# A graph kernel's edge selections: place numbers in PSUM, degree selections in PSUM, and one operation per chunk in layer 1

## What was changed

The place numbers are copied (and converted to float32) from `IOTA` to PSUM bank 7 before the degree sums and before each of the four layers. `select` and `place` compare that copy with the edges' places, so one of their two inputs lies in PSUM and the other in SBUF. The degree selection `SELD` of layer 0 is written to PSUM bank 6 and read from there by `degrees_of`. In layer 1 the comparison and the weighting, two operations of 128x512 per group, become four of 128x128, each of which compares the place numbers with one edge place per partition and multiplies by one norm per partition.

```diff
--- before.py
+++ after.py
@@ -210,7 +210,8 @@
 
         SEL = [v[:, k * Q * P:(k + 1) * Q * P] for v, n in ((XIN, 3), (XT, 2)) for k in range(n)]
         SELX = XT[:, 2 * Q * P:3 * Q * P]
-        SELD, DEGS = XIN[:, 3 * Q * P:3 * Q * P + Q * W], XT[:, 3 * Q * P:3 * Q * P + Q * W]
+        DEGS = XT[:, 3 * Q * P:3 * Q * P + Q * W]
+        SELD, PLACES = PS[6][:, 0:Q * W], PS[7][:, 0:P]
         NS = len(SEL)
         assert NS > AHEAD
         META = WORK[:, 3 * U * D:3 * U * D + 2 * EC]
@@ -1328,7 +1329,7 @@
             def select(into, places):
 
                 return ve.tensor_tensor(
-                    by_window(into), IOTA[:, 0:W].rearrange("p (a n) -> p a n", a=1).to_broadcast([P, Q, W]),
+                    by_window(into), PLACES[:, 0:W].rearrange("p (a n) -> p a n", a=1).to_broadcast([P, Q, W]),
                     by_edge(places).to_broadcast([P, Q, W]), ALU.is_equal)
 
             def by_place(v):
@@ -1337,13 +1338,18 @@
             def place(into, places):
 
                 return ve.tensor_tensor(
-                    by_place(into), IOTA[:, :].rearrange("p (a n) -> p a n", a=1).to_broadcast([P, Q, P]),
+                    by_place(into), PLACES.rearrange("p (a n) -> p a n", a=1).to_broadcast([P, Q, P]),
                     by_edge(places).to_broadcast([P, Q, P]), ALU.is_equal)
 
             def weight_places(into, g):
 
                 return ve.tensor_tensor(by_place(into), by_place(into), by_edge(edges(NRM, g)).to_broadcast([P, Q, P]),
                                         ALU.mult)
+
+            def number_places():
+
+                step(ve.tensor_copy(PLACES, IOTA[:, :]))
+                settle()
 
             def degrees_of(into, chosen, first):
 
@@ -1452,6 +1458,7 @@
 
             def sum_weighted():
 
+                number_places()
                 for g in range(AHEAD):
                     load_window(g)
                     load_spots(g)
@@ -1502,12 +1509,15 @@
 
                 def choose(g):
                     if layer == 1:
-                        step(place(SEL[g % NS], edges(DST, g)))
-                        settle()
-                        weight_places(SEL[g % NS], g).then_inc(s_sel, 1)
+                        for j in range(Q):
+                            c = Q * g + j
+                            last = ve.tensor_scalar(SEL[g % NS][:, j * P:(j + 1) * P], PLACES, DST[:, c:c + 1],
+                                                    NRM[:, c:c + 1], ALU.is_equal, ALU.mult)
+                        last.then_inc(s_sel, 1)
                     else:
                         place(SEL[g % NS], edges(DST, g)).then_inc(s_sel, 1)
 
+                number_places()
                 for g in range(AHEAD):
                     load_spots(g)
                     choose(g)
```

## The program it belongs to

```python
def _gcn_layer(x, W, b, src, dst, norm, n_nodes):      # _L0_gnn_ref, layers 0 and 1
    xt = x @ W
    msg = xt[src] * norm[:, None]
    agg = jax.ops.segment_sum(msg, dst, num_segments=n_nodes)
    return jax.nn.relu(agg + b)
deg_out = jax.ops.segment_sum(edge_weight, src, num_segments=N_NODES)
deg_in = jax.ops.segment_sum(edge_weight, dst, num_segments=N_NODES)
norm = edge_weight * jax.lax.rsqrt(deg_out[src] * deg_in[dst] + EPS)
...
def gcn_conv(h, W, b):                                  # _L1_gnn_ref, layers 2 and 3
    m = (h @ W)[src] * norm[:, None]
    return jax.ops.segment_sum(m, dst, num_segments=n) + b
```

## Baseline

| | |
|---|---|
| time, median of 3 | 6182.85 us (6171.62 to 6189.11) |
| the profiled execution: time / span | 6184.17 us / 6182.5 us |
| busy: PE / DVE / ACT / POOL | 3914.6 / 2625.1 / 976.7 / 3505.0 us |
| chain that ended last | POOL 51%, PE 21%, issue 17%, DVE 5% |
| of the chain: the gathers, L521 | 50% of the span |
| `place` (L1339) | 832 operations, 343.3 + 223.6 us, 682 ns each |
| `weight_places` (L1345) | 208 operations, 87.6 + 56.8 us, 695 and 693 ns each |
| `select` (L1330) / `degrees_of` (L1350) | 208 each: 402 ns / 426 ns |
| `add_half` (L1361) | 1664 operations, 696.7 us, 419 ns each |
| gathers begun between 620 and 930 us (layer 0) | 244 in 310 us, 235.97 us busy |
| between 2170 and 2480 us (layer 1) | 236 in 310 us, 238.34 us busy |
| between 3410 and 3720 us (layer 2) | 238 in 310 us, 237.81 us busy |
| between 4960 and 5270 us (layer 3) | 238 in 310 us, 237.83 us busy |

### Profiler output for the unedited kernel

One profiled execution on the slowest core, in us unless ns is written; L12 is line 12 of the kernel. 1 busy time (PEld: TensorE's weight loads), 2 busy tenths in 40 slices (PEclk: granted clock), 3 DMA queues, 4 the chain that ended last, 5 costly groups with the idle time before them and its releaser, 6 DMA issues.

```text
span 6182.5 us, 49985 instructions
## 1 busy us (share of the span) xinstructions
PE 3914.6 (63%) x14813; PEld 2789.6 (45%) x14814; DVE 2625.1 (42%) x6504; ACT 976.7 (16%) x2804; POOL 3505.0 (57%) x3534
## 2 busy tenths in 40 slices
PE   5675656567555555588975555555655555574999
PEld 5654444345333333365653333333533333353666
DVE  6766555555444444433453322222422222243334
ACT  6813333334000000022220000000200000011221
POOL 0027777775777777700007777777377777743222
PEclk9987776667777777788987787887787777785999
DMA  2133333333333333300003333333333333325231
GB/s 62 45 90 105 105 105 105 105 105 104 101 99 100 99 100 100 100 8 21 0 22 113 99 101 100 102 103 101 91 102 100 102 101 100 102 60 172 61 97 49
DMA packets 275255, 546.84 MB, mean 88 GB/s; under 512 B 86114, under 2 KB 161107, under 8 KB 275009
## 3 DMA queue, kind: packets, MB, share of 16 engines
q0 software_dynamic: 168496, 457.67, 26.0%
q1 hardware_dynamic: 100246, 79.87, 4.2%
q10 hardware_dynamic: 6268, 6.40, 0.3%
HBM read 485.00 MB, written 61.69 MB: 88 GB/s over the span
## 4 chain that ended last, share of the span: by engine, by line
POOL 51%; PE 21%; issue 17%; DVE 5%; ACT 3%; DMA 2%; DVEq 1%; SPq 0%; POOLq 0%; ACTq 0%
POOL WORK L521 50%; PE PSA L889 4%; PE PSA L879 3%; PE PSA L821 3%; PE PSA L744 2%; DMA WORK<-tab,SRC 2%; ACT ACC L932 2%; PE PSA L829 2%; PE PSA L652 1%; PE PSA L658 1%; POOL slots_x L587 1%; PE PSA L761 1%; PE PSA L731 1%; PE PSA L794 1%; PE PSA L698 1%
## 5 line engine op out<-in xcount | busy, mean ns | idle before, releaser
L521 POOL DMA_INDIRECT WORK<-tab,SRC x3328 | 3304.5, 993 | 2118.6 <-issue 999.4
L698 PE MATMUL PSA<-WORK,XIN 128*128 128x256 f32 x4032 | 1481.1, 532 | 1224.4 <-DMA WORK<-tab,SRC 960.5
L698 PEld LDWEIGHTS PSA<-WORK,XIN 128*128 128x128 f32 x4032 | 1022.4, 266 | 1679.6 <-DMA WORK<-tab,SRC 1078.1
L1361 DVE TENSOR_TENSOR ACC<-ACC,PSA 64x256 f32 x1664 | 696.7, 419 | 2212.3 <-PE PSA L698 2194.1
L698 PE MATMUL PSA<-WORK,XT 128*128 128x256 f32 x2624 | 953.2, 526 | 723.6 <-DMA WORK<-tab,SRC 563.1
L698 PEld LDWEIGHTS PSA<-WORK,XT 128*128 128x128 f32 x2624 | 659.5, 263 | 1019.3 <-DMA WORK<-tab,SRC 694.6
L972 ACT ACTIVATE WORK<-PSA 128x256 f32<-128x256 f32 x147 | 55.1, 377 | 2252.8 <-PE PSA L731 2252.0
L1339 DVE TENSOR_TENSOR XIN<-IOTA,DST 128x512 f32<-128x512 int16 x504 | 343.3, 682 | 7.4 <-issue 6.6
L889 PE MATMUL PSA<-ACC,WORK 128*128 128x256 f32 (+1 forms) x1024 | 223.2, 380 | 6.1 <-ACT WORK L1120 6.1
L1339 DVE TENSOR_TENSOR XT<-IOTA,DST 128x512 f32<-128x512 int16 x328 | 223.6, 682 | 1.2 <-issue 1.2
L879 PE MATMUL PSA<-WORK,ACC 128*128 128x489 f32 (+1 forms) x512 | 213.7, 578 | 5.1 <-ACT WORK L1110 5.1
(11 more groups left out here) (257 smaller groups left out, 3245.5 us busy)
## 6 DMA issues: line engine op xcount, KB each, us to landing
WORK<-tab,SRC POOLq DMA_INDIRECT x3328, 2.8
ACC<-in_L_ffn_w SPq DMA_DIRECT2D x16, 1024.0 KB
tab<-WORK SPq DMA_DIRECT2D x98, 128.0 KB, 1.9
tab<-ACC SPq DMA_DIRECT2D x98, 128.0 KB, 1.8
slots_x<-FILL SPq DMA_DIRECT2D x4, 2080.0 KB, 22.3
ACC<-slots_x SPq DMA_DIRECT2D x8, 910.0 KB
before_y<-X SPq DMA_DIRECT2D x1, 6272.0 KB, 24.2
X<-in_x ACTq DMA_DIRECT2D x1, 6144.0 KB
```

Source lines behind the costliest of these rows:

```text
L521: po.indirect_dma_start(out=ROWS[c % (RS_ * Q)][:, 0:width], out_offset=None, in_=tab[:, :], in_offset=bass.IndirectOffsetOnAxis(ap=SRC[:, ...
L698: last = pe.matmul(PS[h][:, 0:D], chosen[:, j * P:(j + 1) * P], rows[:, 0:D], start=(j == 0), stop=(j == Q - 1))
L1361: return ve.tensor_tensor(rows, rows, PS[h][half, 0:D], ALU.add)
```

## Timing with the edit

Change in run time: -2.3%.

The changed kernel takes 6037.62 us (median of 4, 6026.78 to 6043.17), against 6177.27 us before (median of 4, the three runs ahead of the prediction and one beside the changed kernel). The ratio is 0.9771, with a 95% interval of 0.9752 to 0.9790: faster by 2.3%. The profiled execution took 6026.78 us, with a span of 6025.1 us where the one before had 6182.5 us: 157.4 us less.

What follows compares the result with a forecast made beforehand. The prediction took GpSimd's successive gather starts as the bound: 6183 us, less 156 us of excess start time, plus 10 us for remaining operations and copies, gives 6037 us, 8 times in 10 between 6015 and 6095 us.

Steps and rivals of the forecast that it cites:

- GpSimd's starts bound the layers, so VectorE's own time counts for nothing: All four layers: GpSimd issues 3328 gathers one after another, hardly waiting for VectorE; only the length of a start matters.
- the excess of the starts over their median, 156 us, is all on the path: Gathers of all layers: mean start 993 ns against median 946 ns, 3328 x 0.047 = 156 us, all lengthening the kernel.
- a conflict over access to SBUF, which one PSUM input avoids: Gather starts beside VectorE operations: two SBUF inputs lengthen a start (1.32 us in the example), one PSUM input doesn't.
- The prediction's example of a harmless operation: An addition with one PSUM input covers the gather's start at 804.28 us, which took only 0.95 us.
- 10 us remain, for tiny operations with two SBUF inputs and for the copies: Allowance of 10 us for tiny operations still reading two SBUF inputs and for the place-number copies, themselves about 2 us.
- The strongest rival: Any VectorE SBUF access near a start conflicts; layer 1's operations double its 39 us, giving about 6222 us; slower given 0.03.
- The sum: Whole kernel: 6183 us before, less 156 us of excess, plus 10 us left over, gives 6037 us.

## Looking back

### Why the prediction was right

**The main cause.** The kernel became faster because GpSimd's starts of gathers are no longer held up by VectorE operations that read both inputs from SBUF: the 3328 starts took 3155.4 us instead of 3304.5, 149.1 of the 157.4 us by which the profiled span shrank. That it is the place of the inputs was shown by moving it alone: with the place numbers as float32 in SBUF in place of PSUM the kernel took 6118.04 us instead of 6037.62, and with the edges' places in PSUM and the old int16 numbers in SBUF, in the last two layers, it took 6037.61 us. An extra 0.68 us multiplication per group lengthened a layer's starts by 45.6 us with both inputs in SBUF and by nothing with one in PSUM.

**The step: GpSimd's starts bound the layers, so VectorE's own time counts for nothing.** Right. The comparisons are no shorter than before (680 ns for 682), the four operations per group of layer 1 take about what the two did (1.35 us for about 1.38), and 140 us of extra multiplications with a PSUM input left the last layer's starts at 786.50 us for 786.62.

**The step: the excess of the starts over their median, 156 us, is all on the path.** Right. The excess was 24.7, 52.3, 41.5 and 37.6 us in the four layers (their starts of 811.82 to 839.36 us, less 832 x 0.946), and each layer's stretch, from its first gather to its last, shrank by about its own share (27.0, 48.0, 39.0 and 38.0 us). In the last layer no start is above 962 ns any more.

**The step: a conflict over access to SBUF, which one PSUM input avoids.** Right, and the rows tell more of it. The held start ends a fixed time, 0.82 us, after the VectorE operation does: operations that ended 0.35, 0.39 and 0.50 us into a start made it 0.22, 0.26 and 0.37 us longer, each time 0.13 us less. So it looks as if a start is held 0.13 us after it began, and until the operation is over, whatever the operation has left to do. Counted over the trace of the kernel before, this fits 531 of the 552 starts of over 1000 ns, to 0.02 us: 297 of them end so with a comparison (102 us of the excess), 143 with a degree product (17 us), 60 with a weighting (22 us) and 31 with smaller ones.

The prediction's example of a harmless operation was a weak one, as three more rows of the kernel before show:

```profile
803.65 0.68 DVE L1339 TENSOR_TENSOR XIN<-IOTA,DST 128x512 f32<-128x512 int16 x1
...
2216.40 0.85 DVE L1361 TENSOR_TENSOR ACC<-ACC,PSA 64x256 f32 x2 [2.59 <-PE PSA L698]
2216.83 0.95 POOL L521 DMA_INDIRECT WORK<-tab,SRC  x1 [0.30 <-issue]
```

The addition at 804.36 us began 0.08 us after the start at 804.28, while a comparison with two SBUF inputs still ran, until 804.33 us; it ended before the 0.13 us were over. The addition from 2216.40 to 2217.25 us was well under way when the start at 2216.83 us began, and that start took 0.95 us.

The Trainium skill states on its page "SBUF — State Buffer", in the section "Who interferes with whom", that a VectorE instruction with two SBUF inputs contends with a GpSimd instruction that reads SBUF. The trace agrees: a gather reads its list of rows (`SRC`) from SBUF, and the starts beside such operations are the long ones, up to 2.01 us. The Trainium skill says in the same page's section "Summary: rules for kernel authors" that the second one to issue is blocked until the first finishes. With this the trace agrees in part: the held starts end with the operation, but operations whose record begins up to 0.28 us after a start held it too (see what the prediction didn't see). No run here shows which access of the start it is that waits.

**The step: 10 us remain, for tiny operations with two SBUF inputs and for the copies.** The size was right (3155.4 less 3328 x 0.946 is 7.1 us, and the five copies took 1.5 us together, for 2 us forecast), the place wasn't. The rest does not sit at the tiny operations but at full ones that were left as they were: the bias that is added to the node features behind the first 49 groups of layer 1 (0.41 us each), its counterpart in layer 2, and the degree selections during the first gathers of layer 0. A 1.15 us start at 1660.86 us shows the first of them. Counted over the trace, 46 starts are still above 1000 ns, none in the last layer.

**The strongest rival: layer 1's four operations, with two scalars each, double its excess.** That did not happen: layer 1 went from 52.3 to 4.2 us of excess. The 39 us that the prediction took for layer 1's share was a quarter of the 156; it was 52.3. A little of this rival is true: with the place numbers as float32 in SBUF the four operations, with one tensor in SBUF each, held 33 starts, by 3.6 us in all; with the numbers in PSUM they held none.

**The sum: 6183 - 156 + 10 = 6037 us.** The mechanism and the terms were right to a few us; that the sum met the measured 6037.62 us to within 1 us is luck. The executions of the kernel before spread from 6171.62 to 6189.11 us, and against the forecast gain of 146 us the medians differ by 139.7 us and the profiled executions by 157.4 us.

**What the prediction didn't see.** It gave one price for the excess as a whole and didn't ask which operation holds how much. They differ. With the comparison from PSUM and the weighting as an operation of its own with two SBUF inputs, the starts of layer 1 took 6.9 us more than in the changed kernel, where 36 were expected from what one such operation per group cost in layers 2 and 3. The weighting waits for the comparison to end, and the 42 starts that it held all began while it ran. An operation that was queued right behind another without a wait also held starts that had begun before it: the same multiplication cost 50.8 us without a wait, with 60 of its 94 held starts begun before it, and 19.4 us behind one. This is no complete rule: in layer 0, with the numbers as float32 in SBUF, the comparison was queued behind the degree product, and of the 159 starts that began up to 0.25 us before it none was held.

So fusing comparison and weighting, on top of the numbers in PSUM, was worth about 7 us of starts in this kernel, which the times don't show beyond their spread, and the place numbers in PSUM nearly all of the rest outside layer 0. (In the kernel before, where the comparison held starts too, the weighting held 60 starts by 22 us; the share depends on the order in which the two are changed.) In layer 0, putting the numbers back to SBUF brought back 4.2 of 23.1 us; the rest is likely the degree product, which now reads its selection from PSUM: before, 143 of the 179 starts of over 1000 ns in that layer were longer by the time at which it ended in them, less 0.10 to 0.15 us, 16.9 us in all. That part was not put back alone.

### What to carry to other kernels

Where GpSimd's starts of indirect DMAs are the bound, compare their mean with their median: the difference times their number (here 47 ns x 3328 = 156 us) is what something holds them up by, and the timeline beside the longest of them tells what. If it is a VectorE operation with both inputs in SBUF, one input in PSUM removed it here, and either input would do. The comparison was no slower for it (680 ns for 682); layer 1's four fused operations are (397 ns from PSUM, 346 from SBUF), which cost nothing here, since VectorE is not the bound. Look at what else reads two SBUF inputs there, and at what is queued behind what, before counting operations.

### What the runs showed of the hardware that was not expected

- A VectorE operation with two SBUF inputs that was queued behind another without a wait held a start that had begun up to 0.28 us before the operation's own recorded start. With an extra multiplication per group, one that was queued began 0.21 us after a gather's start and made it 0.76 us longer (1.71 us); one that had waited began 0.13 us after a gather's start, which took the usual 0.95 us. Why it holds earlier than its record begins is open, and in layer 0 a comparison queued behind the degree product held none of 159 starts that began up to 0.25 us before it.
- The comparison takes the same time whether its numbers come as float32 from PSUM (680 ns), as float32 from SBUF (681 ns), or as int16 from SBUF with the other input in PSUM (676 ns).
- The four fused operations of layer 1 took 397 ns each with the numbers in PSUM and held no start; with the numbers in SBUF they took 346 ns and held 33 of the layer's 832 starts, although only one of their inputs is a whole tensor and the other two are one value per partition. Why is open.
